# GpSimd adds the outputs of tiles 12 and 13 of a fused attention and int8 layer in halves

**Trace summary.** The page is one execution under the profiler, slowest core; times in us unless marked ns, Lnnn a source line. Parts: engine busy times, 40 slices in busy tenths (PEclk is TensorE's granted clock), DMA queues, the critical chain, the costliest instruction groups (busy, mean ns, idle before and its releaser), DMA issues.

```text
span 342.8 us, 5612 instructions; the slowest of 8 cores (341.8 to 342.8 us)
## 1 busy us (share of the span) xinstructions
PE 331.0 (97%) x1788; PEld 162.9 (48%) x1788; DVE 199.9 (58%) x372; ACT 115.9 (34%) x216; POOL 83.4 (24%) x52
## 2 busy tenths in 40 slices
PE   6799999999999999999999999999999999999994
PEld 6654555554444444444454444444444444444442
DVE  1535777730544443421445378787887878868884
ACT  1345543431000000221275243434434434524770
POOL 5004100001000000000112055252554534452563
PEclk9999999999999999999999999999999999999999
DMA  5999999954400000061143158766676665696417
GB/s 123 235 185 272 240 246 213 174 161 129 123 0 1 2 0 2 0 134 55 20 99 101 32 115 161 153 87 191 149 175 161 155 164 105 162 189 138 77 65 244
DMA packets 45020, 43.16 MB, mean 126 GB/s; under 512 B 34112, under 2 KB 34368, under 8 KB 44992
## 3 DMA queue, kind: packets, MB, share of 16 engines
q1 hardware_dynamic: 40624, 34.41, 41.3%
q0 software_dynamic: 4368, 8.39, 13.9%
HBM read 31.52 MB, written 8.39 MB: 116 GB/s over the span
## 4 chain that ended last, share of the span: by engine, by line
PE 88%; DMA 5%; issue 2%; POOL 1%; DVE 1%; ACT 1%; POOLq 1%; SPq 1%; DVEq 0%; ACTq 0%
PE psF L364 25%; PE psF L474 17%; PE psF L490 15%; PE psBF L510 12%; PE psBF L457 8%; PE psF L398 4%; DMA wv_sb<-wv 4%; PE psF L378 3%; PE psBF L348 2%; PE psF L510 2%; DMA AT_sb<-A_sb 1%; POOL outf L324 1%; ACT xnT L785 1%; POOLq L221 1%; DVE st L611 0%
## 5 line engine op out<-in xcount | busy, mean ns | idle before, releaser
L317 POOL TENSOR_TENSOR x1b<-x,bb_sb 128x1024 f32<-128x1024 f32 x15 | 35.2, 2350 | 164.3 <-DVE x L646 164.3
L490 PE MATMUL psF<-Vt,AT_sb 128*128 128x512 bf16 x272 | 61.3, 379 | 0.5 <-DMA AT_sb<-A_sb 0.5
L474 PE MATMUL psF<-xnT,QT 128*128 128x512 bf16 (+3 forms) x320 | 61.4, 347 | 0.0
L836 ACT ACTIVATE A_sb<-psF,st 128x1024 bf16<-128x1024 f32 (+7 forms) x24 | 20.6, 860 | 84.4 <-DVE st L615 79.0
L510 PE MATMUL psBF<-wqt_sb,xqT 128*128 128x512 bf16 x208 | 47.3, 379 | 0.3 <-DVE xqT L750 0.3
L474 PEld LDWEIGHTS psF<-xnT,QT 128*128 128x128 bf16 x320 | 30.2, 98 | 30.5
L364 PE MATMUL psF<-wv_sb,xnT 128*128 128x512 bf16 x192 | 43.4, 379 | 0.5 <-ACT xnT L785 0.5
L490 PEld LDWEIGHTS psF<-Vt,AT_sb 128*128 128x128 bf16 x272 | 25.9, 98 | 30.2 <-issue 1.0
L646 DVE SCALAR_TENSOR_TENSOR x<-psF,st,xr 128x512 f32<-128x512 f32 x32 | 23.3, 746 | 16.5 <-PE psF L490 16.2
L324 POOL TENSOR_TENSOR outf<-t,x1b 128x1024 f32<-128x1024 f32 x12 | 28.2, 2353 | 16.9 <-DVE t L676 16.9
L611 DVE TENSOR_REDUCE st<-psF 128x1 f32<-128x1024 f32 (+7 forms) x24 | 21.5, 911 | 18.5 <-PE psF L474 12.5
(11 more groups left out here) (75 smaller groups left out, 316.7 us busy)
## 6 DMA issues: line engine op xcount, KB each, us to landing
xbuf<-x SPq DMA_DIRECT2D x16, 512.0 KB, 10.2
xr<-x SPq DMA_DIRECT2D x16, 512.0 KB, 5.2
y<-outf SPq DMA_DIRECT2D x14, 512.0 KB, 3.4
wv_sb<-wv POOLq DMA_DIRECT2D x8, 256.0 KB, 16.6
wqT_sb<-wqT POOLq DMA_DIRECT2D x4, 512.0 KB, 26.7
wkT_sb<-wkT POOLq DMA_DIRECT2D x4, 512.0 KB, 29.9
wqt_sb<-wqt POOLq DMA_DIRECT2D x1, 2048.0 KB, 10.8
wsb_sb<-wsb SPq DMA_DIRECT2D x1, 512.0 KB, 5.2
```

What stands on the lines that cost most here:

```text
L317: g.tensor_add(x1b_of(h)[:], x1[h % 2][:], bb[:]).then_inc(sem["s_x1b"], 1)
L474: ins = te.matmul(psS[k][:, b:b + n], QT[:, kc * S + ti * 128: kc * S + (ti + 1) * 128], xnT[:, c0:c0 + n], start=(kc == 0), stop=(kc == K ...
L490: ins = te.matmul(psMM[:, sl * 512:(sl + 1) * 512], AT_sb[h % 2][:, jj, :], Vt[:, jj * D + sl * 512: jj * D + (sl + 1) * 512], start=(jj = ...
L836: s.activation(A_sb[i % 2][:, lo * 128:hi * 128], psS[k][:, 0:(hi - lo) * 128], AF.Exp, scale=1.0 / 32.0, bias=stt[:, 2:3], accum_out=stt[ ...
```

**Old kernel.**

| what | value |
|---|---|
| time, median of 3 runs | 344.66 us (344.4 to 410.07) |
| profiled execution: its time, its span | 344.49 us, 342.8 us |
| spans of the 8 cores | 341.8 to 342.8 us, granted clock 0.996 to 1.000 |
| busy: PE, DVE, ACT, POOL | 331.0, 199.9, 115.9, 83.4 us |
| chain that ended last: PE, DMA, POOL | 88%, 5%, 1% |
| add of a whole tile on POOL (L324) | 12 adds, 28.2 us, 2353 ns each |
| stores of whole tiles (y from outf) | 14 of 512 KB, median 3.4 us from issue to landing |
| DVE copy of the transposed xq (L750) | at 329.36 us, 0.69 us; the next matmul at 330.30 waits for it |

**Computes.**

```python
def attn(x, Wk, Wq, Wv):
    K, Q, V = x @ Wk, x @ Wq, x @ Wv
    scores = einsum('bnd,bmd->bnm', Q, K) / sqrt(1024)
    scores = where(causal, scores, -inf)
    return softmax(scores, axis=-1) @ V

def ffn(x):                                   # 1024 -> 1024, int8
    x_scale = max(amax(abs(x), axis=-1), 1e-6) / 127
    x_q = clip(round(x / x_scale), -128, 127)
    return (x_q @ weight_q.T) * x_scale * weight_scale + bias

x = x + attn(layernorm(x), Wk, Wq, Wv)
x = x + ffn(layernorm(x))
```

**Change tried.** GpSimd adds tiles 12 and 13 as two adds of 512 columns each. An add waits for its own half of `s_t2` alone, and counts on a new semaphore, `s_outh`, on which tile 14's half counts too. The store of tile 12 or 13 still covers the whole tile and waits for both of its halves. VectorE's waits on the adds are put on the two semaphores: tile 14's scaling waits for tile 11's add, tile 15's for both halves of tile 12. (LATE is 11, NTP 14, NT 16.)

```diff
--- before.py
+++ after.py
@@ -51,7 +51,7 @@
 
     "s_bn2", "s_stat2", "s_negm2", "s_ln2", "s_rstd2", "s_nmr2", "s_xn1",
     "s_amax", "s_xsc", "s_inv", "s_xqf", "s_rnd", "s_trq", "s_xqT", "s_xqTl",
-    "s_ffn", "s_t2", "s_out", "s_outl", "s_cst",
+    "s_ffn", "s_t2", "s_out", "s_outh", "s_outl", "s_cst",
 )
 
 
@@ -263,7 +263,10 @@
                         sem[f"d_xqT{m % 2}"], 16)
                 if 0 <= j < NTP:
                     tj = ORDER[j]
-                    sy.wait_ge(sem["s_out"], j + 1)
+                    if j <= LATE:
+                        sy.wait_ge(sem["s_out"], j + 1)
+                    else:
+                        sy.wait_ge(sem["s_outh"], 2 * (j - LATE))
                     sy.dma_start(y_h[tj * 128:(tj + 1) * 128, :], outf[j % 2][:]).then_inc(
                         sem[f"d_y{j % 2}"], 16)
                 if i < NT:
@@ -279,7 +282,7 @@
             rows = slice(ORDER[j] * 128, (ORDER[j] + 1) * 128)
             sy.wait_ge(sem["s_outl"], 1)
             sy.dma_start(y_h[rows, HALVES[0]], t2_of(j)[:, HALVES[0]]).then_inc(sem["d_y0"], 16)
-            sy.wait_ge(sem["s_out"], NTP + 1)
+            sy.wait_ge(sem["s_outh"], 2 * (NTP - LATE) - 1)
             sy.dma_start(y_h[rows, HALVES[1]], t2_of(j)[:, HALVES[1]]).then_inc(sem["d_y0"], 16)
             j = NT - 1
             rows = slice(ORDER[j] * 128, (ORDER[j] + 1) * 128)
@@ -329,14 +332,21 @@
                     add_out(i - LAG)
             add_bias(NT - 2)
             add_bias(NT - 1)
-            for j in range(LATE, NTP):
-                add_out(j)
+            add_out(LATE)
+            for j in range(LATE + 1, NTP):
+
+                for sl in range(2):
+                    g.wait_ge(sem["s_t2"], 2 * j + sl + 1)
+                    g.wait_ge(sem["s_x1b"], j + 1)
+                    g.wait_ge(sem[f"d_y{j % 2}"], 16 * (j // 2))
+                    g.tensor_add(outf[j % 2][:, HALVES[sl]], t2_of(j)[:, HALVES[sl]],
+                                 x1b_of(j)[:, HALVES[sl]]).then_inc(sem["s_outh"], 1)
 
             j = NTP
             g.wait_ge(sem["s_t2"], 2 * (j + 1))
             g.wait_ge(sem["s_x1b"], j + 1)
             g.tensor_add(t2_of(j)[:, HALVES[1]], t2_of(j)[:, HALVES[1]],
-                         x1b_of(j)[:, HALVES[1]]).then_inc(sem["s_out"], 1)
+                         x1b_of(j)[:, HALVES[1]]).then_inc(sem["s_outh"], 1)
 
         def tensor_program(te):
             def transposes(t):
@@ -671,7 +681,7 @@
 
                     v.wait_ge(sem["s_xqf"], NT - 1)
                 else:
-                    v.wait_ge(sem["s_out"], j - 2)
+                    v.wait_ge(sem["s_out"], LATE + 1)
                 v.wait_ge(sem["s_ffn"], 2 * j + sl + 1)
                 v.scalar_tensor_tensor(t2_of(j)[:, cols], psFFN(j, cols), st3[j % 6][:, 27:28],
                                        wsb[:, cols], ALU.mult,
@@ -696,7 +706,7 @@
 
             def scale_last(n):
                 j = NT - 1
-                v.wait_ge(sem["s_out"], j - 2)
+                v.wait_ge(sem["s_outh"], 2)
                 v.wait_ge(sem["s_ffn"], 2 * j + n + 1)
                 v.scalar_tensor_tensor(t2_of(j)[:, LAST[n]], psFFN(j, LAST[n]),
                                        st3[j % 6][:, 27:28], wsb[:, LAST[n]], ALU.mult,
```

**Estimate beforehand.** In the last 15 us TensorE's matmuls and VectorE's scaling set the pace, behind them the stores of y. Earlier store traffic takes 0.5 to 1.0 us off about 344.5 us, giving 343.8 us, range 343.1 to 344.7.

**After the run.** Run time stayed within half a per cent, down by 0.26%.

| | before | after |
|---|---|---|
| time, median of 22 runs each | 344.75 us | 343.88 us |
| ratio after / before | | 0.9974, 95% interval 0.9967 to 0.9980 |
| profiled execution: its time, its span | 344.49, 342.8 us | 343.87, 342.2 us |
| busy DVE, POOL | 199.9, 83.4 us | 199.8, 84.1 us |

The kernel became 0.87 us faster; the forecast was 343.8 us. One of the 22 runs before (410.07 us) and two of those after (375.06 and 410.15 us) were slow ones with a lower clock on one die, and all ratios leave such runs out. The slowest cores of the two profiled executions are not at the same place when the tail begins (TensorE's last matmul ends at 337.84 us before and 338.25 us after), so places are compared by their distance from that end.

What follows compares the result with a forecast made beforehand.

Steps and rivals of the forecast that it cites:

- Tile 12's first half fills GpSimd's gap: Tail on GpSimd: first half runs before 330.97 us; second ends near 332.2 instead of 333.32, tile 13 near 334.8 instead of 336.12.
- Tile 14's half gains only about 0.6 us: Tail on GpSimd: tile 14's half is scaled near 335.2 us, so its add gains only some 0.6 us.
- Nothing in the last arithmetic waits for these adds: Kernel's end: VectorE's last two adds at 338.61 us follow TensorE's last matmuls; last store still issued by 339.90.
- The DMA engines are idle and then overfull: Store traffic: 8 GB/s from 336 to 337 us, share 1.01 at 340 to 341; tile 13's 512 KB would use the gap.
- half to two thirds of that: Kernel's end: share of 512 KB's 1.3 to 1.7 us transfer taken off, given as 0.5 to 1.0 us.
- The way to slower: VectorE's transposed xq copy, beside GpSimd's first half, might take 1.2 us instead of 0.69; with DMA gain lost, 345.1 us.
- The other part of that way: GpSimd's tail: waits between the smaller adds eat the DMA gain, part of the 345.1 us case.

**Why the prediction was right.**

The main cause of the 0.87 us (343.88 against 344.75 us, ratio 0.9974) is that the store of tile 13, and the store of tile 14's first half behind it in SyncE's queue, are issued about 1 us earlier, counted from TensorE's end, and move in time in which the DMA engines had stood idle; the last store then finds a shorter backlog. With the new adds kept and only tile 13's store held back to its old place, the time was again that of the kernel before (ratio 1.0009, interval 0.9994 to 1.0024).

- *Tile 12's first half fills GpSimd's gap, and tiles 12 and 13 end 1.1 to 1.3 us earlier.* Right for tile 12 (1.08 us). Tile 13 came out at 0.98 us: its two half adds took 2.94 us where the whole add had taken 2.84; both lose time to VectorE's add of tile 14's first half. That term was oversized by 0.1 to 0.3 us.
- *Tile 14's half gains only about 0.6 us.* It gained 0.66 us, as its scaled half comes late.
- *Nothing in the last arithmetic waits for these adds.* Right but for a trifle: from TensorE's end to VectorE's last add it took 0.08 us less (1.43 against 1.51 us), since GpSimd's last add no longer ran beside VectorE's add of tile 15's first piece. In the kernel before, the trace names GpSimd (tile 13's add) as what released tile 15's scaling. But the code waits there only for tile 12's add, which had ended at 333.32 us; TensorE's first group for tile 15 ended within 0.1 us of tile 13's add, and with the adds a us earlier the scaling still started 1.64 us ahead of TensorE's end. That wait was TensorE's.
- *The DMA engines are idle and then overfull; 512 KB moved into the gap take 0.5 to 1.0 us off the end.* Right, 0.87 us, of which the profiled executions show 0.59 us behind the last issue (mean of the 8 cores). The gap was not used up, though: with tile 12's store earlier as well it lies a us further ahead. What the prediction did not say is that the order of the stores held bytes back too: tile 14's first half had been ready at 333.91 us and was issued at 336.61, behind tile 13's store. Storing it first in the kernel before, with no add touched, gave a ratio of 0.9980 (interval 0.9963 to 0.9996).
- *At 300 to 400 GB/s 512 KB is 1.3 to 1.7 us, and half to two thirds of that come off about 344.5 us: 343.8.* Half to two thirds would be 0.65 to 1.13 us and not 0.5 to 1.0, and the share was a guess. That 343.8 lies so near to 343.88 us is in part luck: the start was 0.25 us under the median of the kernel before (344.75 us), and the 0.7 us taken off were 0.17 us under the measured gain.
- *The way to slower: the copy of the transposed xq, for which TensorE waits, is slowed by GpSimd's first half beside it.* It was not: it took 0.69 us both with GpSimd idle and with GpSimd adding throughout. The other part of that way, waits between smaller adds, is real but small: with tile 13 alone in halves its adds took 0.13 us longer (2.97 against 2.84) and the kernel 345.71 us beside 345.55 for the kernel before (ratio 1.0017, interval 1.0005 to 1.0029).

Of the two splits, then, tile 12's brings the gain: with tile 12 alone in halves the ratio was 0.9977 (interval 0.9964 to 0.9989), with tile 13 alone there was no gain. Tile 13's halves start (332.61 us) when both are already scaled (332.43 us), so that its split has nothing to gain.

**What to carry to other kernels.**

At the end of a kernel, look at the DMA engines us by us: an idle stretch followed by a full one that lasts past the last arithmetic is a sign that a store issued earlier might shorten the end. It need not shorten it byte for byte: here the 256 KB of one store, exchanged with the one ahead of it, were estimated at 0.65 to 0.85 us (at 300 to 400 GB/s), and the time from TensorE's end to the core's end became 0.35 us shorter (4.34 against 4.69 us). Find what holds those stores: here a whole-tile add that waited for a second half while its engine stood idle, and a queue in order in which a ready store stood behind one that wasn't. Split an operation only where its first part is ready while its engine is idle; where both parts were ready, the split cost a little here (0.13 us).

**What the runs showed of the hardware.**

In these runs an add of two SBUF tiles on VectorE and one on GpSimd ran side by side for a small part at most; the one that started second was held up. With VectorE first (333.22 us), its add of 128x512 took 0.69 us and GpSimd's of 128x1024 2.84 in place of 2.35; with GpSimd first (332.99 us), GpSimd's took 2.35 and VectorE's 1.97 us, ending 0.55 us after GpSimd's. The same 0.55 us, from GpSimd's end to VectorE's, stands in three more places where VectorE's add of 128x512 began during a GpSimd add: beside GpSimd's last add in the kernel before (337.35 and 337.90 us), with tile 13 alone in halves (338.35 and 338.90 us), and beside tile 13's first half in the kernel after (333.88 and 334.43 us). VectorE's scalings from PSUM (0.74 to 0.75 us) and its copy from PSUM (0.69 us) took the same time with GpSimd adding beside them and without.

The Trainium skill, in its page SBUF — State Buffer, section "Who interferes with whom", says that a VectorE instruction with two SBUF inputs contends with a GpSimd instruction that reads SBUF. The Trainium skill says there too: "Issue order, not op shape, decides who blocks". And a VectorE instruction with at most one SBUF input, outside the 2-port perf modes, does not contend by the same section of the Trainium skill. The numbers above agree on all three.

Left open: the time from the last issue to the end of the core varies among the 8 cores for the same bytes, from 1.76 to 2.52 us in the kernel after and from 1.82 to 2.89 us in the kernel before with the two stores exchanged. What sets that was not tried.
